# Subtracting the low parts of the key and value weights on GpSimd in four instructions in place of one

## The edit

The subtraction of a low part, one instruction over 128x4x256 values, becomes four instructions over 128x256 values each, issued one behind the other. The semaphore is raised by the last one.

```diff
                     pool.wait_ge(hi_done, 2 * n + part + 1)
-                    pool.tensor_tensor(lo[:, :, :], src[:, :, :], hi[:, :, :].bitcast(F32), ALU.subtract)\
-                        .then_inc(lo_done, 1)
+                    for k in range(KT):
+                        low = pool.tensor_tensor(lo[:, k, :], src[:, k, :], hi[:, k, :].bitcast(F32), ALU.subtract)
+                    low.then_inc(lo_done, 1)
```

## The program it belongs to

```python
k_, v_ = jnp.split(kv @ Wkv + bkv, 2, axis=-1)            # layer 0, 8 key/value heads of 128
k = (kv @ Wk).reshape(bsz, kv_len, KV_HEADS, HEAD_DIM)    # layer 1, kv = context and latents
v = (kv @ Wv).reshape(bsz, kv_len, KV_HEADS, HEAD_DIM)
...
s = jax.nn.silu(jnp.einsum('bsh,ih->bsi', x, w_gate))     # I = 1376
k = int(K_FACTOR * I)
_, idx = jax.lax.top_k(-jnp.abs(s), k)
flat = flat.at[rows, idx.reshape(B * S, k)].set(0.0)
s = s * jnp.einsum('bsh,ih->bsi', x, w_up)
return jnp.einsum('bsi,hi->bsh', s, w_down)
```

## Where the time went without the edit

| What | Value |
|---|---|
| Median of the timed runs | 477.71 us |
| The profiled execution, own time | 476.19 us |
| The profiled execution, span | 474.4 us |
| TensorE busy | 439.1 us (93%) |
| VectorE busy | 215.3 us (45%) |
| ScalarE busy | 173.2 us (37%) |
| GpSimd busy | 77.9 us (16%) |
| The 16 low-part subtractions | 38.2 us |
| The search on VectorE, first to last operation | 197.5 to 271.4 us |
| Low parts subtracted in the search, starts | 222.35, 228.22, 253.21, 264.59 us |
| First key low part, start and duration | 14.38 us, 2.35 us |
| TensorE's first product of key weights, start | 17.54 us |

### One profiled run, no edit

One profiled execution on the slowest core, in us unless ns is written; L12 is line 12 of the kernel. 1 busy time (PEld: TensorE's weight loads), 2 busy tenths in 40 slices (PEclk: granted clock), 3 DMA queues, 4 the chain that ended last, 5 costly groups with the idle time before them and its releaser, 6 DMA issues.

```text
span 474.4 us, 7454 instructions
## 1 busy us (share of the span) xinstructions
PE 439.1 (93%) x2851; PEld 329.0 (69%) x2851; DVE 215.3 (45%) x564; ACT 173.2 (37%) x515; POOL 77.9 (16%) x89
## 2 busy tenths in 40 slices
PE   5999999999999979999999199999999999999984
PEld 4596796797589566599998046585766866675552
DVE  4213233134132543399999821332535235543555
ACT  4322322232231541547666103337445245441020
POOL 4421021003002100114413201121322013000001
PEclk9999999999999999999999679999999999999997
DMA  8961500920480498031522501991676140040000
GB/s 297 370 240 59 208 1 8 358 80 0 153 291 1 149 346 247 4 93 58 202 68 83 183 1 53 328 373 42 226 263 236 36 171 8 1 178 1 0 1 11
DMA packets 40819, 64.38 MB, mean 136 GB/s; under 512 B 3950, under 2 KB 21518, under 8 KB 40784
## 3 DMA queue, kind: packets, MB, share of 16 engines
q1 hardware_dynamic: 40304, 63.64, 38.5%
q10 hardware_dynamic: 224, 0.23, 0.1%
q0 software_dynamic: 256, 0.04, 0.1%
HBM read 63.77 MB, written 0.13 MB: 135 GB/s over the span
## 4 chain that ended last, share of the span: by engine, by line
PE 70%; DVE 19%; DMA 4%; ACT 2%; issue 2%; SPq 1%; POOL 1%; POOLq 0%; DVEq 0%
PE bankA L534 29%; PE bankTO L713 6%; PE bankW L730 6%; PE bankA L514 5%; PE bankS L684 5%; DVE work L1451 3%; PE bankTO L693 3%; DVE work L1433 3%; DMA wq_sb<-in_L_attn_w_gate 2%; DMA wq_sb<-in_L_xattn_Wq 2%; DVE small L1453 2%; PE bankW L817 2%; PE bankA L630 2%; PE bankA L579 1%; DVE small L1435 1%
## 5 line engine op out<-in xcount | busy, mean ns | idle before, releaser
L534 PE MATMUL bankA<-wv_hi,ctx_hi 128*128 128x256 f32 x256 | 74.7, 292 | 0.0
L534 PE MATMUL bankA<-wv_hi,ctx_lo 128*128 128x256 f32 x256 | 72.4, 283 | 0.0
L534 PE MATMUL bankA<-wv_lo,ctx_hi 128*128 128x256 f32 x256 | 72.4, 283 | 0.0
L534 PEld LDWEIGHTS bankA<-wv_hi,ctx_hi 128*128 128x128 f32 x256 | 49.0, 191 | 3.1 <-issue 2.6
L534 PEld LDWEIGHTS bankA<-wv_lo,ctx_hi 128*128 128x128 f32 x256 | 49.1, 192 | 0.6 <-issue 0.5
L534 PEld LDWEIGHTS bankA<-wv_hi,ctx_lo 128*128 128x128 f32 x256 | 49.0, 192 | 0.0
L1215 DVE COPY kv<-bankA 128x512 f32<-128x512 f32 (+1 forms) x22 | 14.8, 678 | 50.4 <-PE bankA L534 45.6
L534 PE MATMUL bankA<-wk_hi,ctx_hi 128*128 128x256 f32 x128 | 37.1, 290 | 0.0
L534 PE MATMUL bankA<-wk_lo,ctx_hi 128*128 128x256 f32 x128 | 36.2, 283 | 0.0
L534 PE MATMUL bankA<-wk_hi,ctx_lo 128*128 128x256 f32 x128 | 36.2, 283 | 0.0
L1142 POOL TENSOR_TENSOR wk_lo<-wk_in,wk_hi 128x1024 fp32r<-128x1024 f32 x8 | 19.0, 2374 | 104.4 <-ACT wk_hi L950 104.4
(11 more groups left out here) (235 smaller groups left out, 823.1 us busy)
## 6 DMA issues: line engine op xcount, KB each, us to landing
wo_sb<-in_L_xattn_Wo SPq DMA_DIRECT2D x8, 2048.0 KB, 8.8
wq_sb<-in_L_xattn_Wq SPq DMA_DIRECT2D x7, 2048.0 KB, 9.0
wk_in<-in_L_xattn_Wk SPq DMA_DIRECT2D x8, 512.0 KB, 7.3
wv_in<-in_L_xattn_Wv SPq DMA_DIRECT2D x8, 512.0 KB, 8.2
wq_sb<-in_L_ffn_w SPq DMA_DIRECT2D x12, 256.0 KB, 3.4
wq_sb<-in_L_attn_w_gate SPq DMA_DIRECT2D x10, 256.0 KB, 4.6
wq_sb<-in_L_attn_w_up SPq DMA_DIRECT2D x10, 256.0 KB, 5.8
wo_sb<-in_ctx SPq DMA_DIRECT2D x8, 256.0 KB, 4.7
```

Of the source, the lines that this page charges most:

```text
L534: mm = pe.matmul(dst, st(a, k), mv(b, k), start=(k == 0 and n == 0), stop=(k == KT - 1 and n == 2))
```

## Timing with the edit

Faster: a run takes 1.1% less time than it did.

The changed kernel takes 472.66 us (median of four runs, 472.25 to 472.99) against 477.97 us for the kernel before (four runs, 476.9 to 479.03: the three runs given ahead and one more). The ratio is 0.9889, with a 95% interval of 0.9864 to 0.9913: about 5.3 us faster.

What follows compares the result with a forecast made beforehand. TensorE, busy for most of the span, was taken to wait on VectorE's search at its end. About 1 us gained, nearly all at the search's first low part, gave 476.7 us, range 474.6 to 480.2 us.

Steps and rivals of the forecast that it cites:

- That a delay of VectorE in the search is a delay of the end: At the top-k search's end TensorE stands 11.6 us for VectorE's last multiply, so VectorE's delay counts one for one.
- that VectorE waits for GpSimd's whole instruction: In the search, some VectorE operations wait out each of four GpSimd subtractions: about 2.1, 1.9, 1.9 and 2.3 us.
- That VectorE gets its turn between two pieces: At the search's first low part, VectorE passes between pieces, its first wait shrinking from 2.1 us to about 0.5.
- The strongest way to a slower kernel: GpSimd keeps VectorE out through all four pieces: each wait grows 0.7 us, 2.8 us in all, time 480.5 us.
- The size of a piece: On GpSimd, a piece of 256 columns takes about 0.8 us; four take about 3.1 us in place of 2.37.
- The fixed part of an instruction: On GpSimd, about 0.27 us is fixed, as 336 columns fewer save 0.70 us.
- The sum of about 1 us: Total gain over the search's low parts: 1 us at the first place, nothing to 0.5 us at the pair and scan.
- The first place: Search's first low part: waits of about 0.5 us before and after the counting pass replace 2.1 us; 1 us gained.
- The second low part: Second subtraction in the search: its wait was estimated at about 1.9 us, and no gain was named for it.
- The third: Search's low part beside a pair of operations: dependent operations can meet a piece each, so nothing to 0.5 us gained.
- the fourth place: Search's low part at the scan: dependent operations can meet a piece each, so nothing to 0.5 us gained.
- The very first key part: It ends 0.75 us later and just fits before TensorE reads it at 17.5 us.

## Afterwards

### Why the time fell by 5.3 us where 1.0 us was forecast

The main cause, in one number: the top-k search on VectorE went from 73.90 to 68.34 us, 5.56 us shorter. TensorE stands waiting for its last multiply (11.6 us before, 6.1 us after), so the end moved with it. In the kernel before, VectorE waited for GpSimd at four places of the search, one for each low part subtracted there, 8.20 us in all; in the changed kernel it waits 2.66 us. With the low parts of the search alone in pieces the kernel took 473.2 us (ratio 0.9913) and its search 68.38 us; with the other twelve alone in pieces it took 478.37 us (ratio 1.0008); with the four cut to nearly nothing the search took 65.72 us and the kernel 470.19 us.

**That a delay of VectorE in the search is a delay of the end, and that VectorE waits for GpSimd's whole instruction: right.** TensorE's wait fell by as much as the search did. The Trainium skill, in "SBUF — State Buffer", section "Who interferes with whom", says that VectorE operations with two SBUF inputs, or in a two-port mode, and a GpSimd instruction that reads SBUF block each other for the whole instruction, and that a `tensor_scalar` which writes out its accumulator is not concerned. The traces agree: the threshold update of 0.16 us, which has two SBUF inputs, took 2.23 us beside the whole subtraction and 0.60 us beside the first piece, while the counting pass, a `tensor_scalar` with accumulator, took its 0.93 us beside running pieces.

**That VectorE gets its turn between two pieces: right.** Beside the first low part of the search it passed after the first of the four pieces, ran its counting pass during the next, and waited once more for the last: 0.44 + 0.36 us in place of 2.07. The strongest way to a slower kernel, GpSimd holding on through all four pieces, did not occur.

**The size of a piece: slightly too large.** About 0.8 us was estimated, and 0.74 to 0.75 us measured, with four in 2.8 us rather than 3.1. (The fixed part of an instruction was put at 0.27 us; the two rows that it was worked out from give 0.25. Nothing hangs on it.)

**The sum of about 1 us: wrong, and this is the step that failed.** It priced each of the four places as it stood in the old trace, and did not carry the time won at one place forward to the next. The first place was right (1 us forecast, 1.27 measured). The second low part was given no gain and brought 1.13 us. The third, beside a pair of 64x1 comparisons, was given nothing to 0.5 us and brought 0.98 us: the pair and the threshold update behind it waited 0.47 and 0.50 us.

At these two places the lead was at work already. In the kernel before, the second low part held a pass over 128x688 values for 2.02 us. In the changed kernel VectorE was 1.27 us ahead, and its next steps were the counting pass, which does not wait, and a pair of comparisons at 230.43 us. A whole instruction of 2.37 us from 229.12 us would have ended at 231.49 us and cost 1.06 us. So, as an estimate from these rows, the lead accounts for about 1.0 us of the 1.13 and the pieces for the rest. How the third place's 0.98 us divides is open. There the low part began in the same hundredth of a microsecond (254.11 us) as a threshold update that got past it. No run had the first low part alone in pieces, which would settle both.

The largest part missed was at the fourth place, a scan over 128x688 values near the end of the search, which had waited 2.16 us. The first three bring 3.38 us, and with that lead VectorE reached its scan before GpSimd came to the last low part. The lead alone would have been too short: GpSimd's instruction for the key norm (a power over 128x4 values, ahead of the last low part) had to wait for VectorE's scan (2.23 us in place of 1.01), and ScalarE's rounding and GpSimd's last subtraction came later by that much. Less these 1.22 us, the subtraction would have started at 265.50 us, an estimate, ahead of VectorE's last multiply at 265.88. It started at 266.72 us, when VectorE was done at 266.75. So that wait was gone whole, where at most 0.5 us had been allowed.

Two runs show that this is the lead and not the pieces of that low part. With the last low part whole and the first three in pieces, the search took 68.54 us, its scan undisturbed. With the last one alone in pieces, VectorE had no lead and waited 1.39 us there, and the kernel took 477.81 us (ratio 0.9997). So for a VectorE without a lead the scan's place gains 0.77 us, a little over the 0.5 us that had been allowed.

**Outside the search nothing was expected, and nothing came:** ratio 1.0008 with only those twelve low parts in pieces. The very first key part was to end 0.75 us later and just fit before TensorE reads it. It took 2.79 us in place of 2.35, 0.44 us longer, and ended at 18.19 us in the changed kernel's profile, where TensorE began its first product of key weights at 18.41 us. So it did fit.

### What to carry to other kernels

Where a critical chain of short VectorE steps shares its time with a long GpSimd instruction, cut the GpSimd instruction into pieces. Here GpSimd took 0.4 us more for each low part, and VectorE waited 0.8 to 1.0 us in place of 2.0 where the two still met. Before pricing such a change, add the waits up place by place and carry the time won at each place forward: ask which later collision the lead shifts or removes, above all near the end of the chain, and whether the other engine is delayed as well. To see what is at most to be had, cut the suspected instruction to a few elements (here 8.2 us of the search), which also shows what the change leaves: 2.66 us of waits.

### What the runs showed of the hardware

- The blocking goes both ways and in turns. With the last low part alone in pieces, beside four dependent VectorE operations, the four pieces took 5.31 us instead of 2.8, and VectorE's operations took 2.12, 0.97, 1.28 and 1.28 us instead of 1.59, 0.93, 0.87 and 0.87. Neither engine shut the other out.
- Small operations are held like large ones. On VectorE a threshold update of 128x1 values waited 2.07 us for a whole subtraction, and a pass over 128x688 values 2.02 us. On GpSimd the 128x4 step of the key norm took 2.23 us instead of 1.01 beside the scan.
- The product behind the search (22 matmuls) took 6.79 to 8.24 us over the seven profiles of this study, 7.38 before and 8.24 after the change. It goes with the granted clock over the product: 0.78 in the shortest, 0.72 before and 0.64 after the change. In these three the clock was at the lower of its two levels (0.50, which is 1.2 GHz) when the product began, after TensorE had stood waiting for the search, and rose to the higher (1.00, 2.4 GHz) within the product: some 2.9, 4.1 and 5.9 us from its start, as an estimate from slices of 1 us. The product does not go with the length of that wait: after waits of 6.1 to 6.2 us it took 8.24, 7.12 and 6.79 us. What sets the moment at which the clock rises stays open; it is part of the spread of single profiles.
